# An attention layer's batches written out, landmarks reordered, and the order of a router phase changed

## The chip, the cores and the metric

One core of a Trainium2 chip runs the whole program. The metric is the device time of one execution in microseconds, as the median of several runs.

## What is computed

x is 8 batches (B) of 512 tokens with 256 features. Four layers are applied, each on a layer norm of x and added to it: a Nyström attention ("layer A"), a router with experts, a causal attention ("layer B"), and the same router and experts again.

```python
# layer A, 16 heads of 64; the landmarks q_l, k_l are means over 8 tokens
attn1 = softmax(q @ k_l.T); attn2 = softmax(q_l @ k_l.T); attn3 = softmax(q_l @ k.T)
z = attn2.T / (max(col sums) * max(row sums))     # the maxima over all batches and heads
for _ in range(6):
    az = attn2 @ z
    z = 0.25 * z @ (13 * I - az @ (15 * I - az @ (7 * I - az)))
out = attn1 @ z @ (attn3 @ v)
out = (out + conv13(out)) @ w_fc + b_fc           # 13 taps along the tokens, one filter per head
...
# router, per token
x = x + sigmoid(ln1 @ Wr) * (ln1 @ Wv) @ Wo;  state = ln1 @ Ws
h = ln2(x);  bids = conf(h) * capital_shares * difficulty(h) + h @ W_aff;  winner = argmax(bids)
expert 0, 1:  square(relu(h @ K)) @ V             # only for the tokens it won
expert 2:     (h @ W1 * sigmoid(state @ W2)) @ W3
```

## The kernel before

The program is a row of stages with a barrier between them, each a block in which TensorE, VectorE, ScalarE, GpSimd and SyncE have instruction lists of their own, ordered by hand and joined by semaphores. The eight PSUM banks are handed round by a list of fills in the order of use (`Fills`); `full`, `read` and `free` are the waits on them. Matrices in float32 are split into a high and a low part and multiplied in three passes; ScalarE makes the high part, VectorE (in layer A) or GpSimd (partly in the router) the low one (`second_part`). In the profile: landmarks 0 to about 105 us, layer A to 1041, router run 0 to 1303, its experts to 1508, layer B to 2065, router run 1 to 2309, its experts to the end.

**Landmarks** (`landmarks`, L160). For all batches it makes the landmark queries and keys (`pool` sums the tokens, `proj` projects them in two halves of four batches), the similarities attn2 (`sim`, the tile `a`) and their transposes (`aT`), and writes them to memory in HBM. SyncE's list is: landmarks of half 0, `a` and `aT` of batch 0, landmarks of half 1 (8 stores), then the loads for batch 0 (`load_a` 2, `load_landmarks` 4), then `store_a(1)` to `store_a(7)` (2 stores each). At the end VectorE takes the maxima of the sums (`lm_top`), GpSimd reduces them over the partitions (`partition_all_reduce`, L349), and VectorE makes the inverse bound. A barrier follows.

**Layer A** (`layer_a`, L512). One batch after the other. `rounds` (L589) runs batches 0 to 6 in a hardware loop on each engine, with waits on register values, each followed by a semaphore increment `core.met`; batch 7 is written out. The 20 steps of the matrix inverse (`w0`, then t, u, wz, six times) are put between the other work at places `mark(i)`; w0 of a batch stands at `mark(0)`, the start. On VectorE the first of them uses the inverse bound. At the end of a batch TensorE does: convolution of head pair 0 (`convolve`, L998), the product with v, convolution of pair 1, the four products fc (L1064), then it waits for their low parts (`g_lo`, L642), and adds up y over the pairs (L1080), with the convolution of pair j put ahead of the y product of pair j-1. Convolutions go through a ring of 2 tiles.

**Router** (`router`, L1145; 9 steps j = 0 to 8, and m = j-1). The first half of the work of batch j and the second half of that of batch m are in one step. The main items by engine:

- TensorE: R and V (L1718), turn of h (L1735), S, the router's product (L1799), U (W1), the turned logits, att (L1727), turn of x for j+1, W3 (L1727), rank (L1827).
- VectorE: gate, low part of h (L1356), in run 0 and in some steps the preparation of weights, `normalise(j+1)` (L1374, writes xq), `statistics(j+2)`, gt (L1496), logits and routing (L1409 to L1427), first sum (L1504), low part of x, second statistics, `add_third` (L1445), `place` (L1432, writes the positions of the tokens of batch m), second normalisation (L1528, writes the rows hq).
- GpSimd: `into_x(m)` (L1585), `deviations(j+1)` (L1555 to L1563; nine small operations in a chain, after which VectorE may normalise), low part of g, low part of t (L1568), `scatter(m-1)` (L1575), second deviation (L1604, L1606).

`scatter(n)` is four indirect writes which bring the rows hq of batch n to their positions in `scratch_rows`, from which the experts load them (L1889). Ahead of the steps VectorE waits for constants (L1456) before its first statistics; GpSimd clears a tile (`empty`), waits for the constants, and then does deviations 0 and 1. SyncE clears `scratch_rows` with nine transfers of that tile (L1309), and loads the raw W1 and W3 behind them (L1277; in run 0, where weights are prepared).

Of the kernel before, what the change touches and what calls it, by code (L numbers as in the profile page):

```python
# [113 lines left out]
class Core:  # L114


    def __init__(self, nc, ctx):
# [8 lines left out]
        self.waits_met = {  # L126
            e: ctx.enter_context(nc.semaphore(f"waits_met_{e}")) for e in ("pe", "act", "dve", "pool", "sp")
        }
# [12 lines left out]

    def met(self, eng, name):


        eng.sem_inc(self.waits_met[name], 1)
# [14 lines left out]
def landmarks(core, la, dram):  # L160
# [3 lines left out]
    with ExitStack() as ctx:  # L164
# [6 lines left out]
        xn_of = lambda b: ring[b % 2] if b else la.xn  # L171
        xsum = buf("lm_xsum", [P, CT, B * M])
        neg_max, row_sum, row_rcp = (buf(n, [P, B, NP]) for n in ("lm_neg_max", "lm_row_sum", "lm_row_rcp"))
        sums, top, top_all, bound = buf("lm_sums", [P, 2, B, NP]), buf("lm_top", [P, 2]), buf("lm_top_all", [P, 2]), buf("lm_bound", [P, 1])
# [3 lines left out]
        later = wv_raw.rearrange("p (b j m) -> p b j m", b=BATCHES_H, m=M)  # L178
        aT_of = lambda b: aT[:, b] if b < BATCHES_H else later[:, b - BATCHES_H]

        names = ("stats_done", "mv_done", "norm_steps", "xn_done", "max_done", "exp_done", "sum_done", "rcp_done", "a_done", "rows_summed",
                 "columns_summed", "top_done", "top_all_done", "bound_done", "zeroed", "eyes_done", "wv_hi", "wv_lo", "centred")
# [6 lines left out]
        work = [("pool", b) for b in range(BATCHES_H)]  # L189
        for i in range(PROJ):  # L190
            work += [("proj", 0, i)] + ([("pool", BATCHES_H + i // 2)] if i % 2 else [])
        work += [("sim", 0), ("proj", 1, 0), ("proj", 1, 1), ("sim", 1), ("proj", 1, 2), ("proj", 1, 3), ("sim", 2), ("proj", 1, 4), ("aT", 0),
                 ("proj", 1, 5), ("sim", 3), ("proj", 1, 6), ("aT", 1), ("proj", 1, 7)]
        for b in range(4, B):
            work += [("sim", b), ("aT", b - 2)]
        work += [("aT", B - 2), ("aT", B - 1)]
# [17 lines left out]
        with nc.Block() as block:  # L214

            @block.sync
            def _(sp):
# [32 lines left out]
                store_landmarks(1)  # L250
# [4 lines left out]
                for b in range(1, B):  # L255
                    store_a(b)
# [5 lines left out]
            def _(act):  # L262
                def centre(b):
                    act.wait_ge(s["norm_steps"], (b + 1) * NORM_STEPS)
                    if b >= 3:
                        act.wait_ge(*full("pool", b - 2))
# [32 lines left out]
                for i in range(PROJ):  # L299
                    project(0, i)  # L300
                    if i % 2 == 0:
                        if i:
                            take_sums(BATCHES_H + i // 2 - 1)
                        centre(BATCHES_H + i // 2)
                take_sums(B - 1)
                act.wait_ge(wv_loaded, 16)
                nc.scalar.activation(la.wv[0][:].rearrange("p k n -> p (k n)"), wv_raw, ACT.Copy).then_inc(s["wv_hi"], 1)
                for i in range(PROJ):
                    project(1, i)
                    if i % 2:  # L310
                        exponentials(i // 2)
                        if i >= 5:
                            take_turned((i - 5) // 2)
                for b in range(4, B):
                    exponentials(b)
                    take_turned(b - 2)
                take_turned(B - 2)
                take_turned(B - 1)

            @block.gpsimd  # L320
            def _(pool):
# [21 lines left out]
                pool.wait_ge(la.loaded, la.loads)  # L343
                g.tensor_tensor(la.band[:], la.band[:], la.centre[:].unsqueeze(1).to_broadcast([P, HA, BAND]), ALU.add).then_inc(s["centred"], 1)
                for b in range(B):
                    pool.wait_ge(s["rcp_done"], b + 1)
# [7 lines left out]
            def _(dve):  # L354
# [8 lines left out]
                dve.wait_ge(s["wv_hi"], 1)  # L363
                flat = [w[:].rearrange("p k n -> p (k n)") for w in la.wv]
                v.tensor_tensor(flat[1], wv_raw, flat[0].bitcast(F32), ALU.subtract).then_inc(s["wv_lo"], 1)

                for b in range(B + 5):
                    if b < B:
                        dve.wait_ge(*full("sim", b))
                        v.tensor_reduce(neg_max[:, b], grid(fl.data("sim", b)), AX_X, ALU.max, negate=True).then_inc(s["max_done"], 1)  # L370
                        dve.wait_ge(s["max_done"], b + 1)
                        v.tensor_tensor(a[:, b], grid(fl.data("sim", b)), spread(neg_max[:, b]), ALU.add).then_inc(fl.released("sim", b), 1)
                    if 1 <= b <= B:
                        c = b - 1
                        dve.wait_ge(s["exp_done"], c + 1)
                        v.tensor_reduce(row_sum[:, c], a[:, c], AX_X, ALU.add).then_inc(s["sum_done"], 1)
                        dve.wait_ge(s["sum_done"], c + 1)
                        v.reciprocal(row_rcp[:, c], row_sum[:, c]).then_inc(s["rcp_done"], 1)
                        dve.wait_ge(s["rcp_done"], c + 1)
# [2313 lines left out]
```

## Time and profile before

| | |
|---|---|
| median of 3 runs | 2524.63 us (2522.56 to 2524.73) |
| the profiled execution | 2525.91 us, its span 2524.1 us |
| mean granted clock of TensorE | 0.941 |
| busy: TensorE matmul, weight load | 2212.3 us (88%), 1799.4 us |
| busy: VectorE, ScalarE, GpSimd | 1459.8 us (58%), 1029.8 us, 682.2 us |

The execution's time includes some us around the span, in which nothing is recorded. Engines are PE (TensorE), PEld (its weight loads), DVE (VectorE), ACT (ScalarE), POOL (GpSimd), SP (SyncE). All times in rows are us from the span's start. Shares of the whole span are a mean over stages with different limits.

### The profile page before, as it was taken

Reading aid. Unit: us, or ns where it says so; the run is one execution under the profiler, and the core shown is the slowest. Engines: PE = TensorE matmul, PEld = TensorE weight load, DVE = VectorE, ACT = ScalarE, POOL = GpSimd, SP = SyncE. Lnnn points to the kernel's source line nnn. Section 1 sums busy time; section 2 is a strip of 40 time slices with the busy share of each in tenths; the row PEclk is TensorE's granted clock in tenths of the full one; section 3 lists DMA queues with packets and bytes.
Section 4 is the critical chain, followed back from the end, with each engine's and each line's share of the span. In section 5 each row is a group of like instructions: output and inputs, shape, how many; then the busy total and the mean of one; then the engine's idle time right before and its main releaser. Section 6 shows DMA issues by size and latency. Waiting matters only on the chain. (4 is left out here: it accounts for less than half of the span.)

```text
span 2524.1 us, 52175 instructions
## 1 busy us (share of the span) xinstructions
PE 2212.3 (88%) x19494; PEld 1799.4 (71%) x19494; DVE 1459.8 (58%) x3304; ACT 1029.8 (41%) x1986; POOL 682.2 (27%) x776
## 2 busy tenths in 40 slices
PE   7799999999999999699949983789999968895998
PEld 6678887888787888577749981455555536775998
DVE  2555554646374645288736653666666627874665
ACT  4333433333343333244415541355555544342554
POOL 3110110101010101156622232334334205662222
PEclk9899999999999999799979996899999988997999
DMA  6400000000000000312347756544444416112775
GB/s 212 138 10 10 10 10 10 10 10 18 2 18 2 18 2 1 103 38 88 129 166 227 225 159 153 93 82 78 77 78 84 72 59 208 43 43 92 217 240 139
DMA packets 155908, 212.85 MB, mean 84 GB/s; under 512 B 51656, under 2 KB 140000, under 8 KB 150368
## 3 DMA queue, kind: packets, MB, share of 16 engines
q1 hardware_dynamic: 142140, 191.38, 26.8%
q0 software_dynamic: 12864, 17.38, 4.1%
q8 instruction: 172, 2.82, 0.5%
q10 hardware_dynamic: 672, 0.79, 0.2%
q14 instruction: 60, 0.49, 0.1%
HBM read 141.80 MB, written 67.69 MB: 83 GB/s over the span
## 5 line engine op out<-in xcount | busy, mean ns | idle before, releaser
L2288 DVE TENSOR_REDUCE b_neg_max<-bank 128x1 f32<-128x512 f32 (+2 forms) x384 | 178.8, 506 | 140.6 <-PE bank L2521 138.3
L2411 ACT ACTIVATE b_probsT<-bank 128x512 f32<-128x512 f32 x320 | 183.2, 604 | 175.1 <-PE bank L2521 148.3
L2018 PE MATMUL bank<-e_hT_hi,k_rwkv 128*128 128x256 f32 x1088 | 215.0, 284 | 2.8 <-DVE e_hT_lo L1921 2.8
L2018 PEld LDWEIGHTS bank<-e_hT_hi,k_rwkv 128*128 128x128 f32 x1088 | 177.8, 192 | 3.6 <-DVE e_hT_lo L1921 3.6
L786 POOL TENSOR_TENSOR probs<-probs,rcp 128x512 f32<-128x512 f32 x64 | 66.7, 1043 | 395.3 <-DVE rcp L663 395.3
L2032 PE MATMUL bank<-v_rwkv_hi,e_hidden_hi 128*128 (+1 forms) x544 | 153.6, 282 | 0.0
L2032 PE MATMUL bank<-v_rwkv_hi,e_hidden_lo 128*128 (+1 forms) x544 | 153.6, 282 | 0.0
L2018 PE MATMUL bank<-e_hT_lo,k_rwkv 128*128 128x256 f32 x544 | 152.5, 280 | 0.0
L2032 PE MATMUL bank<-v_rwkv_lo,e_hidden_hi 128*128 (+1 forms) x544 | 152.0, 279 | 0.0
L1979 ACT ACTIVATE e_relu<-bank,k_bias 128x256 f32<-128x256 f32 x272 | 113.3, 469 | 73.6 <-PE bank L2018 62.4
L2521 PE MATMUL bank<-b_k_stacked,b_q_stacked 96*128 96x512 bf16 (+3 forms) x512 | 124.4, 304 | 0.0
L642 DVE TENSOR_TENSOR conv_lo<-bank,conv_hi 128x512 fp32r<-128x512 f32 x64 | 44.2, 691 | 136.6 <-ACT conv_hi L800 136.6
L2521 PE MATMUL bank<-b_q_stacked,b_k_stacked 99*128 99x512 bf16 (+3 forms) x512 | 122.0, 301 | 0.0
L955 PEld LDWEIGHTS bank<-pi_t,wz 64*64 64x64 f32 x3072 | 98.2, 135 | 31.7 <-issue 29.1
L955 PE MATMUL bank<-pi_t,wz 64*64 64x64 f32 x3072 | 111.1, 221 | 2.7 <-DVE pi_t L709 2.7
L1940 DVE TENSOR_TENSOR e_square<-e_relu 128x512 f32<-128x512 f32 x136 | 93.9, 691 | 24.6 <-ACT e_relu L1979 17.4
L768 POOL TENSOR_SCALAR a_rstd<-a_mv 128x4 f32<-128x4 f32 x7 | 1.6, 231 | 392.9 <-DVE a_mv L626 374.7
L2018 PEld LDWEIGHTS bank<-e_hT_lo,k_rwkv 128*128 128x128 f32 x544 | 104.6, 192 | 0.0
L2511 PE MATMUL bank<-masks,ident 128*128 128x128 bf16 x256 | 57.4, 224 | 52.0 <-DMA b_k_stacked<-scratch_b_parts 33.1
L1942 DVE TENSOR_TENSOR e_hidden_lo<-e_square,e_hidden_hi 128x512 fp32r<-128x512 f32 x136 | 94.1, 692 | 15.1 <-ACT e_hidden_hi L1983 0.8
L2032 PEld LDWEIGHTS bank<-v_rwkv_hi,e_hidden_lo 128*128 128x128 f32 x544 | 102.4, 188 | 0.0
L2032 PEld LDWEIGHTS bank<-v_rwkv_lo,e_hidden_hi 128*128 128x128 f32 x544 | 102.3, 188 | 0.0
(360 smaller groups left out, 6327.0 us busy)
## 6 DMA issues: line engine op xcount, KB each, us to landing
k_rwkv<-scratch_k SPq DMA_DIRECT2D x32, 2048.0 KB, 7.3
scratch_b_parts<-b_part SPq DMA_DIRECT2D x96, 128.0 KB, 2.1
b_q_stacked<-scratch_b_parts SPq DMA_DIRECT2D x96, 128.0 KB, 4.5
b_k_stacked<-scratch_b_parts SPq DMA_DIRECT2D x96, 128.0 KB, 4.4
e_rows<-scratch_rows SPq DMA_DIRECT2D x34, 258.0 KB, 7.6
scratch_rows<-f_hq SPq DMA_DIRECT2D x16, 516.0 KB, 7.9
x_tokens<-in_x_dram SPq DMA_DIRECT2D x8, 512.0 KB, 6.5
scratch_x_out<-x_tokens SPq DMA_DIRECT2D x8, 512.0 KB, 3.2
```

The lines of the kernel that those rows point to most:

```text
L642: nc.vector.tensor_tensor(lo, fills.data(*name)[:], hi.bitcast(F32), ALU.subtract).then_inc(fills.released(*name), 1)
L786: nc.gpsimd.tensor_tensor(probs, probs, spread(rcp1[:, f], NP), ALU.mult).then_inc(s["probs1_done"], 1)
L955: last = nc.tensor.matmul(data[h, j * M:(j + 1) * M], lhs[h, j], rhs[h, j], start=True, stop=True)
L1940: nc.vector.tensor_tensor(flat(sq[:, q % 2]), flat(r[:, q % 2]), flat(r[:, q % 2]), ALU.mult).then_inc(s["square_done"], 1)
L1942: nc.vector.tensor_tensor(flat(h2[1][:, q % SQ_RING]), flat(sq[:, q % 2]), flat(h2[0][:, q % SQ_RING]).bitcast(F32), ALU.subtract).then_in ...
L1979: nc.scalar.activation(r[:, q % 2, n], fl.data("h", q)[:, n * ROWS:(n + 1) * ROWS], ACT.Relu, bias=ff.k_bias[i % 2][:, 2 * c + n:2 * c + n ...
L2018: last = nc.tensor.matmul(data[:, half * ROWS:(half + 1) * ROWS], ff.k_part(i % 2, a)[:, k, at:at + P], hT[b][:, i % 2, k], start=n == 0, ...
L2032: last = nc.tensor.matmul(fl.data("e", i)[:, t * C:(t + 1) * C], h2[a][:, q % SQ_RING, half, t * P:(t + 1) * P], values[b], start=chunk == ...
L2288: last = nc.vector.tensor_reduce(neg_max[:, half % 2, t, head + e:head + e + 1], data[:, at:at + (t + 1) * P], AX_X, ALU.max, negate=True)
L2411: nc.scalar.activation(probsT[:, ring, u], fl.data("st", pair, u)[:], ACT.Exp, scale=DB ** -0.5).then_inc(fl.released("st", pair, u), 1)
L2511: nc.tensor.matmul(data[:, at:at + P], ident16[:], mask[:, 0:P], start=True, stop=False, skip_group_check=True)
L2521: last = nc.tensor.matmul(data[:, at:at + size], weights[:, tile:tile + P], moving[:, first:first + size], start=False, stop=True, skip_gr ...
```

## The change

**Landmarks.** Batches 4 to 7 are pooled after the first half of the projections instead of between its parts, similarities 0 to 3 are made before the second half, and two of the normalised tiles lie in a spare part of `a`. SyncE stores `a` of batches 1 and 2 before the landmarks of half 1, behind the loads for batch 0. The maxima, the all-reduce and the bound go to layer A (`la.sums` is kept), where GpSimd does the all-reduce ahead of its first batch.

**Layer A.** All eight batches are written out, with constants in the waits; `core.met` is gone. The ring of convolutions has 3 tiles, `convolve(2)` stands before the wait for fc's low parts, and each later convolution one y product earlier. In batch 0, w0 stands behind the fourth projection part, `("u", 1)`, instead of at the start, with the bound ahead of it.

**Router.** VectorE does statistics and the first normalisation before the constants, GpSimd its deviations 0 and 1 before clearing `empty`. In each step from j = 2 on GpSimd begins with `scatter(m-1)`. Steps 7 and 8 get an order of their own on all engines: in step 7 the routing stands before S and U, in step 8 the routing stands between U's halves, the positions and rank before gt and W3, and VectorE instead of GpSimd makes the last low part of t.

```diff
 # landmarks, SyncE
                 store_landmarks(0)
                 store_a(0)
-                store_landmarks(1)
                 sp.wait_ge(s["zeroed"], ZEROED)
                 sp.wait_ge(stored_first, 64)
                 la.load_a(sp, 0)
                 la.load_landmarks(sp, 0)
-                for b in range(1, B):
+                for b in range(1, 3):
+                    store_a(b)
+                store_landmarks(1)
+                for b in range(3, B):
                     store_a(b)
...
 # landmarks, order of the work
+        work = [("pool", b) for b in range(BATCHES_H)] + [("proj", 0, i) for i in range(PROJ)]
+        work += [("sim", 0), ("pool", 4), ("pool", 5), ("sim", 1), ("pool", 6), ("pool", 7), ("sim", 2), ("sim", 3)]
         for i in range(PROJ):
+            work += [("proj", 1, i)] + ([("aT", i // 2)] if i in (1, 3, 5) else [])
+        work += [("sim", 4), ("sim", 5), ("aT", 3), ("sim", 6), ("aT", 4), ("sim", 7), ("aT", 5), ("aT", 6), ("aT", 7)]
...
 # landmarks, GpSimd (now in layer A, ahead of the batches)
-                pool.wait_ge(s["top_done"], 2)
-                g.partition_all_reduce(top_all[:], top[:], P, MAX_ALL).then_inc(s["top_all_done"], 1)
...
 # layer A, every engine
-        def rounds(eng, batch, step):
-
-            with eng.Fori(0, B - 1) as it:
-                batch(it, False, lambda i: step(inverse_fills, it, i))
-            batch(B - 1, True, lambda i: step(inverse_fills, B - 1, i))
+        def rounds(batch, step):
+            for it in range(B):
+                batch(it, it == B - 1, lambda i: step(inverse_fills, it, i))
...
 # layer A, VectorE (TensorE and ScalarE alike)
                 def batch(it, last, mark):
-                    mark(0)
+                    if it:
+                        mark(0)
...
                             if (name, k) == ("u", 1):
+                                if it == 0:
+                                    inverse_bound()
+                                    mark(0)
                                 mark(1)
...
 # layer A, TensorE
+                    convolve(it, 2)
                     for j in range(1, NP + 1):
-                        if 2 <= j < NP:
-                            convolve(it, j)
+                        if 2 <= j < NP - 1:
+                            convolve(it, j + 1)
                         if j == 1:
                             for k in range(4):
                                 pe.wait_ge(*fills.read(it, "fc", k))
...
 # router, VectorE: ready((consts_loaded, CONSTS)) and what follows it now in constants()
+                if j == 0:
+                    constants()
...
+                if j == B - 1:
                     logits_of(m)
                     route(m)
+                    first_sum(j)
+                    second_statistics(j)
+                    gated_third(m)
+                    second_normalise(j)
                     add_third(m)
                     place(m)
+                elif j == B:
+                    logits_of(m)
+                    route(m)
+                    place(m)
+                    gated_third(m)
+                    last_third_lo()
+                    add_third(m)
...
 # router, GpSimd
-            g_.memset(empty, 0.0).then_inc(s["empty_done"], 1)
-            ready((consts_loaded, CONSTS), (s["empty_done"], 1))
-            g_.tensor_scalar(empty[:, :, ID_COL], ids[:], float(B * T), None, ALU.add).then_inc(s["empty_done"], 1)
...
             deviations(0)
             deviations(1)
+            g_.memset(empty, 0.0).then_inc(s["empty_done"], 1)
+            ready((consts_loaded, CONSTS), (s["empty_done"], 1))
+            g_.tensor_scalar(empty[:, :, ID_COL], ids[:], float(B * T), None, ALU.add).then_inc(s["empty_done"], 1)
             for j in range(B + 1):
                 m = j - 1
+                if j >= 2:
+                    scatter(m - 1)
                 if m >= 0:
                     ready((s["xn_done"], (m + 1) * TT), (s["xq_done"], (m + 1) * TT))
                     into_x(m)
...
-                if m >= 1:
-                    scatter(m - 1)
...
 # router, TensorE, last two steps
+                if j == B - 1:
+                    route()
+                    turn_logits()
+                    attention()
+                    to_features(("s", j), "WsW2", xT)
+                    to_features(("u", m), "W1", hT)
+                    third()
+                    rank()
+                elif j == B:
+                    route()
+                    to_features(("u", m), "W1", hT, (0,))
+                    turn_logits()
+                    to_features(("u", m), "W1", hT, (1,))
+                    rank()
+                    third()
```

## Rows read from the trace of the kernel before

**Rows 1.** Windows: stretch, length, busy us by engine, PE clock, DMA share, GB/s

```profile
106.00:1040.00 934.00, 894.37 (x9792) 757.13 (x9792) 506.66 (x1027) 340.60 (x656) 95.52 (x94) 0.97 0.04 10
...
2088.00:2274.00 186.00, 165.89 (x957) 135.09 (x955) 149.57 (x411) 78.33 (x139) 111.74 (x141) 0.97 0.27 91
```

**Rows 2.** Timeline of the landmarks' end: start, us, engine, line, [idle before <-releaser]

```profile
88.50 0.61 SPq L503 DMA_DIRECT2D a_in<-scratch_a  x1
...
101.50 0.46 SPq L234 DMA_DIRECT2D scratch_aT<-v_a  x1
...
105.85 0.37 PE L955 MATMUL bank<-at 64*64 64x64 f32 x2 [8.95 <-PEq L214]
```

**Rows 3.** Timeline of layer A's first operations on VectorE and GpSimd

```profile
110.27 0.41 DVE L626 BATCH_NORM_AGGREGATE a_mv<-a_stats 128x2 f32<-128x6 f32 x4
...
118.12 0.25 POOL L768 TENSOR_SCALAR a_rstd<-a_mv 128x4 f32<-128x4 f32 x1 [18.23 <-issue]
```

**Rows 4.** Waits in layer A: engine, line <- releaser: us, times, longest

```profile
PE bank L1080 <- DVE g_lo L642: 16.5, 8, 2.3
PE bank L955 <- issue: 14.8, 6, 2.7
```

**Rows 5.** Timeline of TensorE: a convolution, and the start of the written-out batch

```profile
321.82 1.15 PE L998 MATMUL bank<-band,probs 128*64 128x134 f32 x16
...
926.77 1.15 PE L955 MATMUL bank<-at 64*64 64x64 f32 x32
```

**Rows 6.** Timeline of the router's start, run 0 and (last row) run 1

```profile
1050.66 0.23 DVE L1456 CAST f_tri<-f_raw_tri 128x128 bf16<-128x128 f32 x1 [9.86 <-DMA shares<-in_capital_shares_dram]
...
1051.09 10.34 SPq L1309 DMA_DIRECT2D scratch_rows<-f_hq  x9
...
1075.65 0.50 PE L1741 MATMUL bank<-norms,raw 128*128 128x1 f32 x4
...
2079.96 0.23 DVE L1456 CAST f_tri<-f_raw_tri 128x128 bf16<-128x128 f32 x1 [14.08 <-DMA shares<-in_capital_shares_dram]
```

**Rows 7.** The loads of raw weights, line L1277, issue to landing

```profile
DMA to landing us min/median/max: 2.9/4.4/8.5
```

**Rows 8.** Timeline of one router step of run 1, GpSimd, VectorE and TensorE

```profile
2159.34 2.54 POOL L1585 TENSOR_TENSOR x_tokens<-x_tokens,f_x 128x512 f32<-128x512 f32 x2
...
2165.93 0.20 POOL L1563 TENSOR_TENSOR f_both<-f_rstd,f_rstd 128x4 f32<-128x4 f32 x1
...
2166.71 2.89 DVE L1374 TENSOR_SCALAR f_xq<-x_tokens,f_mv,f_both 128x256 f32<-128x256 f32 x4
...
2174.50 1.04 PE L1735 MATMUL bank<-ident,f_xq 128*128 128x128 f32 x8
...
2179.23 0.96 POOL L1575 DMA_INDIRECT scratch_rows<-f_hq,f_position  x1 [0.30 <-issue]
...
2184.18 0.16 DVE L1432 TENSOR_TENSOR f_position<-bank,f_down_by 128x4 uint32<-128x4 f32 x1 [0.22 <-DVE x_tokens L1445]
...
2185.13 2.13 DVE L1528 TENSOR_SCALAR f_hq<-f_x,f_mv,f_rstd 128x256 f32<-128x256 f32 x4 [0.22 <-DVE f_earlier L1435]
```

**Rows 9.** Timeline: positions of batch 0 and 5, run 0, then run 1

```profile
1114.24 0.16 DVE L1432 TENSOR_TENSOR f_position<-bank,f_down_by 128x4 uint32<-128x4 f32 x1 [0.23 <-DVE x_tokens L1445]
...
1245.54 0.16 DVE L1432 TENSOR_TENSOR f_position<-bank,f_down_by 128x4 uint32<-128x4 f32 x1 [0.23 <-DVE x_tokens L1445]
...
2135.66 0.16 DVE L1432 TENSOR_TENSOR f_position<-bank,f_down_by 128x4 uint32<-128x4 f32 x1 [0.22 <-DVE x_tokens L1445]
...
2256.02 0.16 DVE L1432 TENSOR_TENSOR f_position<-bank,f_down_by 128x4 uint32<-128x4 f32 x1 [0.22 <-DVE x_tokens L1445]
```

**Rows 10.** Waits from 1245.7 to 1303, the end of router run 0

```profile
DVE f_gt L1496 <- PE bank L1718: 6.3, 3, 5.1
...
DVE f_hq L1528 <- DMA scratch_rows<-f_hq,f_position: 5.0, 1, 5.0
```

**Rows 11.** Timeline of TensorE at the start of router run 1

```profile
2087.71 1.97 PE L1735 MATMUL bank<-ident,f_xq 128*128 128x128 f32 x8 [22.55 <-DVE f_xq L1374]
```

More of the change, by code:

```diff
@@ new lines, in columns @@
+                def columns(b):
+                    dve.wait_ge(*read("aT", b))
+                    v.tensor_reduce(la.sums[:, 1, b], aT_of(b), AX_X, ALU.add).then_inc(s["columns_summed"], 1)
+                for half in range(2):
+                    first = half * BATCHES_H
+                    for b in range(first, first + BATCHES_H):
+                        shift(b)
+                        if b > first:
+                            rows(b - 1)
+                    rows(first + BATCHES_H - 1)
+                    if half == 0:
+                        dve.wait_ge(s["wv_hi"], 1)
+                        flat = [w[:].rearrange("p k n -> p (k n)") for w in la.wv]
+                        v.tensor_tensor(flat[1], wv_raw, flat[0].bitcast(F32), ALU.subtract).then_inc(s["wv_lo"], 1)
+                        for b in range(3):
+                            columns(b)
@@ L507 @@
 RESTORE = 2
+CONV_RING = 3
 INVERSE_STEPS = [("w0",)] + [
@@ L598, in _ @@
             def _(sp):
-                def reached(semaphore, value):
-                    sp.wait_ge(semaphore, value)
-                    core.met(sp, "sp")
-                with sp.Fori(0, B - 1) as it:
+                for it in range(B - 1):
                     for k in range(4):
-                        reached(*fills.full(it, "g", k))
+                        sp.wait_ge(*fills.full(it, "g", k))
                     la.load_landmarks(sp, it + 1)
                     for g in range(GROUPS):
-                        reached(*inverse_fills.full(it, "w", RESTORE, g))
+                        sp.wait_ge(*inverse_fills.full(it, "w", RESTORE, g))
                     la.load_a(sp, it + 1)
@@ L760, in _ @@
                 dve.sem_inc(s["xn_done"], TT)
-                rounds(dve, batch, step)
+                rounds(batch, step)
             @block.gpsimd
@@ L876, in batch @@
                         first_part(it, "c", j)
-                rounds(act, batch, step)
+                rounds(batch, step)
             @block.tensor
@@ L883, in begin_in @@
                     pe.wait_ge(*fl.free(it, *name))
-                    core.met(pe, "pe")
                     return fl.data(*name)
@@ L939, in values3 @@
                     pe.wait_ge(*fills.read(it, "e3T", j))
-                    core.met(pe, "pe")
                     for t in range(TT):
@@ L1085, in batch @@
                                 last.then_inc(fills.filled("y", t // 2), 1)
-                rounds(pe, batch, step)
+                rounds(batch, step)
 RT = 2
@@ L1489, in _ @@
                     statistics(j + 2)
-                if m >= 0:
-                    if m == 0 and prepares:
-                        ready(read("middle"))
-                    ready((s["t_lo"], m * CT))
-                    for k in range(CT):
-                        ready(full("u", m, k), (s["gate2_done"], m * CT + k + 1))
-                        nc.vector.scalar_tensor_tensor(out=gt[:, k], in0=fl.data("u", m, k)[:], scalar=bias_of("W1", k), in1=gate2[:, m % 2, k],
-                                                       op0=ALU.add, op1=ALU.mult).then_inc(fl.released("u", m, k), 1)
+                if j == 0:
+                    constants()
@@ L1498, in _ @@
+                if m == 0 and prepares:
+                    ready(read("middle"))
+                if j == B - 1:
                     logits_of(m)
                     route(m)
-                if j < B:
-                    ready((s["xn_done"], (j + 1) * TT), (s["x1_added"], j * 2))
-                    for k in range(2):
-                        ready(full("att", j, k))
-                        nc.vector.tensor_tensor(x1[:, 2 * k:2 * k + 2, :], xn[:, 2 * k:2 * k + 2, :],
-                                                fl.data("att", j, k)[:].rearrange("p (t c) -> p t c", c=C), ALU.add).then_inc(
-                            fl.released("att", j, k), 1)
```

365 lines of the change are left out of this document (205 added, 160 removed).

## The prediction

> **What bounds the kernel now.** I read the stages first, by windows: in the attention stage TensorE is busy 894 of 934 us and VectorE 507, so what is worth anything there is a gap on TensorE; in the steps of the router stage TensorE has 166 and VectorE 150 of 186 us, near enough that a chain through three engines can set the step [rows 1]. Then, for each edited place, the timeline of the engine that waits and the table of waits. The reader is to see four things. The landmark stage ends in SyncE's queue: the last transfer is issued at 101.5, TensorE starts at 105.85 after 8.95 idle [rows 2]. In layer A two waits of TensorE stand out: 16.5 us over 8 for the last part of the projection, and 14.8 over 6 that nothing releases [rows 4]. The router's first operation waits for constants, 9.9 us in run 0, 14.1 in run 1 [rows 6]. And in a router step VectorE hardly waits between two positions, while GpSimd's nine small operations end only 0.6 us before VectorE's normalisation begins (2165.93+0.20 against 2166.71) [rows 8].
>
> **Landmarks.** The work itself isn't shortened; its parts change places. What ends the stage is SyncE's queue: 6 loads and 14 stores of `a` from 88.50 to 101.96, 20 transfers of 0.67 us [rows 2]. After, 10 of them (6 loads, stores of 1 and 2) stand ahead of the half-1 landmark stores, so 6.7 us less is left behind those. I take −6.7 for the barrier; the bounds are 0 (the turned `aT` of the last batch is computed as late as before and its store must follow) and −9, the whole idle time. The maximum, GpSimd's all-reduce and the bound move behind the barrier. There w0, with t0 and u0 behind it on TensorE, ScalarE and VectorE, waits for the bound. Price of the all-reduce: from below nothing. From above, by the nearest rows: GpSimd's next ordinary operation after the all-reduce began at 118.12, though its input was there at 110.68, 7.4 us [rows 3]. I take the long one, since here too GpSimd changes over between its ordinary operations and this one; w0 was moved behind the fourth projection part of u, some 5 to 6 us into the batch, so 1.8 (0 to 4) is left over. Landmarks with this: −5 (−8 to +2).
>
> **Layer A.** Loop written out: the 14.8 us over 6 [rows 4] are the back edges. The last batch is already written out, and it starts at 926.77 with no idle time before it [rows 5]: −14.8, and that comparison is why I take all of it. Engines fall idle at these places, and two stretches at half clock follow them: −2.5 (0 to −5). The semaphore increments behind dynamic waits (`core.met`) leave TensorE's queue: −1.5 (0 to −3). By the Trainium skill ("Advanced Engine Details and Errata", Control Flow Timing) a compare-and-branch takes about 108 ns, by which six edges would give 0.6 us, not 14.8. The row shows 2.4 a time, which sides with "Runtime: NRT & Kernel Launch" (Instruction fetch mechanics) of the same skill, where a taken branch out of the window waits for a fetch; the sum needs neither.
> The convolution one ahead: `convolve(2)` now stands before the wait for fc's low part, 16.5 us over 8, 2.06 each [rows 4]; a convolution takes 1.15 [rows 5]. It fills the wait and the rest stays: −1.15 a batch, −9.2; from below 0 (the ring's third tile is not what is waited for), from above −16.5. The order c, y, c, y with one more in hand also removes small waits for ScalarE: within the above. Sum for layer A: −14.8−2.5−1.5−9.2 = −28; I take −27.5.
>
> **Router, start.** Run 0: VectorE's statistics needn't wait for the constants, and could start 9.9 us earlier. But GpSimd's memset comes behind its deviations, so the nine clears, issued 1051.09 for 10.3 us, come some 2 us later, and the raw W1, which is issued behind them and took up to 8.5 us to land, was needed at 1075.65 [rows 6, 7]: 1061.4+2+8.5 is 1071.9, plus its rounding, so no more than 3 us can be used. −2 (0 to −9.9). Run 1 has no raw weights to wait for: −14 (−9 to −14.1) [rows 6]. Together −16.
>
> **Router steps j = 2 to 6, each run.** GpSimd's order was x, deviations, low parts of g and t, indirect writes. Now the writes for the positions that VectorE has just written stand first. An indirect write takes 0.96+0.30 us, four of them 5.0. Behind them on GpSimd: into_x 2.54 and deviations, together 2159.34 to 2166.13 = 6.8. Behind these waits VectorE's normalise(j+1) and all that follows on VectorE to the next position: 2166.71 to 2184.34 = 17.6 [rows 8]. This closes a loop: 5.0+6.8+17.6 = 29.4 us a step. Before, run 1 took 2135.66 to 2256.02 = 120.4 for five steps, 24.1 each; run 0 131.3, 26.3 each, VectorE preparing weights in it [rows 9], which now fits the new wait of 5.3. The writes were hidden before, at the end of GpSimd's step, where it then waited anyway. +5×5.3 = +26.5 in run 1, 147−131.3 = +15.6 in run 0: +42. Bounds: 28.6 a step, if VectorE's wait for the sigmoid vanishes in the new one (−8 in all); 30.4, if the writes take longer beside VectorE (+10).
>
> **Router, last two steps.** In j = 8 VectorE waited for u on TensorE, 6.3 us over 3, and for a landing of writes 5.0, the latter in run 0 only [rows 10]. Routing before u and the position before the rest save of the first some 5; that GpSimd writes earlier in step 7 saves some 3 of the second, W3 being next: −5 in run 1, −8 in run 0 (−6 to −18 together).
>
> Experts and the second attention have no edits. **Sum:** −5−27.5−16+42−13 = −19.5. The profiled run took 2525.9, of which 2524.1 is the span, and the median is 1.3 below it; against the profiled run 2506.4, against the median 2505.
>
> **Rivals.**
> (a) As worked out: 2505, its own range 2493 to 2518. For it: each term has a row.
> (b) The writes don't hold VectorE: GpSimd has room elsewhere, or the deviations come early enough. Then +42 is gone: 2463. Against: 0.6 us of slack [rows 8].
> (c) VectorE's normalisation of hq, 2.13 us, begins 0.8 us after the position [rows 8], just as GpSimd starts its writes, and these wait until it is done: +2.1 × 10 steps = +21, 2526. The Trainium skill ("SBUF — State Buffer", the trap called "DVE blocks DMA") says that GpSimd can't write descriptors while VectorE runs a two-port operation. Before, the writes lay beside VectorE's small routing operations; no row shows them beside hq.
> (d) The other side: the clock. TensorE has 21.5 us of work in a step [rows 1], so a step of 29.4 leaves it idle 7.9 instead of 2.6. After a long idle time the same eight turns took 1.97 instead of 1.04 us [rows 8, 11], which is 1.2 instead of 2.4 GHz. If that sets in at every step, part of att, xT and w3 lies on VectorE's chain: at 4 us a step 10 steps are +40, 2545. It decides from 2.5 us a step on; below it TensorE's 7.9 us hide it.
> (e) Layer A doesn't gain: the instructions of eight written-out batches arrive as late as after a branch. +17 to +19: 2523. Against: batch 7.
> (f) More is gained in layer A (all 16.5) and in the tails: 2490.
>
> **How the numbers follow.** A no-change reading of this kernel is within 0.2%, 5 us. Chances: (a) 0.57, (b) 0.07, (c) 0.10, (d) 0.09, (e) 0.06, (f) 0.11. Faster by over 0.2% (below 2519.6): (a), (b), (f) and a little of (c): 0.77. Same (to 2529.7): most of (c) and (e), 0.12; slower 0.11. Range 2486 to 2529: it leaves out (b) and (d), 0.16, and holds the others.
>
> **What would show it.** Gaps "issue" on TensorE's L955 gone; its wait for g_lo at the y products 0.9 a time; TensorE in layer A from about 101. In steps 2 to 6 position to position 29.4 and VectorE's normalise released by GpSimd's f_both, with some 5 us idle. Run 1's first statistics at the stage's start. I am wrong if normalise isn't waiting (b), if indirect writes last over 1.3 us (c), if the eight turns take 1.97 in the middle of a run (d), or if "issue" gaps appear within layer A (e).

## The result, and the profile after

The changed kernel took 2512.61 us (median of 5 runs, 2505.70 to 2516.89) against 2524.63 (5 runs, 2517.81 to 2526.98): a ratio of 0.9954, with a 95% interval of 0.9932 to 0.9977, so 12 us or 0.5% less. The forecast was 2505 and 20 less. The profiled execution took 2516.89 us, with a span of 2514.7. That profiled execution is the slowest of its five, and runs of one program scatter by 10 to 20 us, so the sizes below are read stage by stage from the two profiles. Milestones are the first matmul of layer A, the first statistics of a router run (of the kernel before: the end of the stage ahead, 9.9 us earlier in run 0 and 13.9 in run 1), the position of batch 0, that of batch 5, and the experts' first load.

| stage | before | after | measured | forecast |
|---|---|---|---|---|
| landmarks, to the first matmul of layer A | 105.85 | 105.88 | 0.0 | -6.7 |
| layer A | 935.2 | 888.2 | -47.0 | -27.5, and +1.8 for the bound |
| run 0, start to position 0 | 73.1 | 75.4 | +2.3 | -2 |
| run 0, steps 2 to 6 | 131.3 | 154.9 | +23.6 | +15.6 |
| run 0, position 5 to the experts | 57.6 | 53.0 | -4.6 | -8 |
| experts and layer B | 763.2 | 767.3 | +4.1 | 0 |
| run 1, start to position 0 | 69.4 | 55.6 | -13.8 | -14 |
| run 1, steps 2 to 6 | 120.4 | 148.2 | +27.8 | +26.5 |
| run 1, position 5 to the experts | 53.2 | 52.8 | -0.4 | -5 |
| experts | 214.8 | 213.5 | -1.3 | 0 |

The sum is -9.4, the difference of the two spans, but for rounding. The total came near the forecast because misses of both signs met: layer A gave 21 us more; the landmarks (7), the tails (8), run 0's start (4) and the steps (9) gave 28 less, and the stages without an edit are 3 longer. How far one stage scatters with its code unchanged is seen in the profiles of the experiments below, which share most of the changed kernel: layer A took 879.1 to 891.5 us, the experts and layer B 756.2 to 767.3, and the start of run 0 72.9 to 75.4.

The answer to [rows 1]: busy time in layer A and in the router steps of run 1 (stretch, length, busy us of PE, PEld, DVE, ACT, POOL, clock, DMA share, GB/s).

```profile
106.00:994.00 888.00, 877.13 (x9792) 744.29 (x9792) 502.39 (x1030) 340.13 (x656) 96.06 (x95) 0.99 0.04 10
2100.00:2248.00 148.00, 117.94 (x640) 97.10 (x639) 102.71 (x293) 49.80 (x91) 82.08 (x105) 0.91 0.11 36
```

The same 9792 matmuls now fill 877 of 888 us, but they are also 17 us shorter in sum than the 894 of [rows 1], and the clock rose from 0.97 to 0.99. In the router steps it is the reverse: TensorE idles 30 of 148 us.

The answer to [rows 4], TensorE's waits in layer A, of which the 14.8 us at the back edges (the jumps to the loop's start) have gone and the wait ahead of the y products fell from 16.5 to 4.7 us:

```profile
PE bank L1084 <- issue: 4.7, 8, 0.6
```

The answers to [rows 8] and [rows 9]: in run 1 VectorE in the step from 2190 on and GpSimd in the next, which is alike, then the positions of batches 0 and 5 in both runs.

```profile
2190.10 0.16 DVE L1441 TENSOR_TENSOR f_position<-bank,f_down_by 128x4 uint32<-128x4 f32 x1 [0.22 <-DVE x_tokens L1454]
...
2195.97 1.29 DVE L1365 TENSOR_TENSOR f_hT_lo<-bank,f_hT_hi 128x512 fp32r<-128x512 f32 x2 [1.18 <-ACT f_hT_hi L1663]
2202.28 1.46 DVE L1383 TENSOR_SCALAR f_xq<-x_tokens,f_mv,f_both 128x256 f32<-128x256 f32 x1 [5.03 <-POOL f_both L1605]
...
2220.46 1.10 POOL L1617 DMA_INDIRECT scratch_rows<-f_hq,f_position  x1 [1.01 <-DVE f_position L1441]
...
2224.41 0.96 POOL L1617 DMA_INDIRECT scratch_rows<-f_hq,f_position  x1 [0.30 <-issue]
2225.39 2.54 POOL L1624 TENSOR_TENSOR x_tokens<-x_tokens,f_x 128x512 f32<-128x512 f32 x2
...
2231.95 0.20 POOL L1605 TENSOR_TENSOR f_both<-f_rstd,f_rstd 128x4 f32<-128x4 f32 x1
...
1069.47 0.16 DVE L1441 TENSOR_TENSOR f_position<-bank,f_down_by 128x4 uint32<-128x4 f32 x1 [0.22 <-DVE x_tokens L1454]
1224.38 0.16 DVE L1441 TENSOR_TENSOR f_position<-bank,f_down_by 128x4 uint32<-128x4 f32 x1 [0.22 <-DVE x_tokens L1454]
2100.23 0.16 DVE L1441 TENSOR_TENSOR f_position<-bank,f_down_by 128x4 uint32<-128x4 f32 x1 [0.22 <-DVE x_tokens L1454]
...
2248.38 0.16 DVE L1441 TENSOR_TENSOR f_position<-bank,f_down_by 128x4 uint32<-128x4 f32 x1 [0.22 <-DVE x_tokens L1454]
```

This is the forecast loop. VectorE's normalisation now waits 5.03 us (5.0 to 6.1 in the five steps) for the last of GpSimd's nine small operations, and GpSimd's list runs without a gap from the first write (0.3 us after the position's end) to f_both: 4.9 us of writes, then 2.54 and 4.2. Position to position is 29.9.

The answer to [rows 2], SyncE's queue and TensorE's start at the landmarks' end:

```profile
84.46 0.32 SPq L223 DMA_DIRECT2D scratch_aT<-aT  x1
84.89 0.56 SPq L216 DMA_DIRECT2D scratch_ql<-ql  x1
...
101.25 0.32 SPq L223 DMA_DIRECT2D scratch_aT<-v_a  x1
...
105.88 0.47 PE L1015 MATMUL bank<-ident,a_xn 128*128 128x128 f32 x1 [5.29 <-DVEq L765]
```

The half-1 landmark stores begin 6 us later than before (78.89 there), and so the queue ends where it ended. But it is no longer what sets the end. In the kernel before, TensorE had been idle for 8.95 us, since 96.9, and the last store was issued 4.6 us after that. Now TensorE's last transposes end at 100.6, 5.29 us before the next stage, and their store follows at 101.25: the stage ends with its own work.

### The profile page after: what moved, and what is told of

It reads as the page before. It is cut to its first block and busy times, and to the rows that moved or that the text cites. A ratio compares the mean times of both kernels' runs of the same rounds, so it can differ in the third digit from the quotient of the medians.

```text
span 2514.7 us, 49191 instructions
## 1 busy us (share of the span) xinstructions
PE 2228.7 (89%) x19494; PEld 1820.6 (72%) x19494; DVE 1463.7 (58%) x3308; ACT 1030.8 (41%) x1986; POOL 683.4 (27%) x772
## 5 line engine op out<-in xcount | busy, mean ns | idle before, releaser
L960 PEld LDWEIGHTS bank<-pi_t,wz 64*64 64x64 f32 x3072 | 97.2, 134 | 32.6 <-issue 23.1
L2035 DVE TENSOR_TENSOR e_hidden_lo<-e_square,e_hidden_hi 128x512 fp32r<-128x512 f32 x136 | 94.1, 692 | 14.8 <-DVE e_square L2033 0.5
L2125 PEld LDWEIGHTS bank<-v_rwkv_hi,e_hidden_hi 128*128 128x128 f32 x544 | 102.2, 188 | 0.0
```

What stands on the lines that cost most here:

```text
L960: last = nc.tensor.matmul(data[h, j * M:(j + 1) * M], lhs[h, j], rhs[h, j], start=True, stop=True)
L2035: nc.vector.tensor_tensor(flat(h2[1][:, q % SQ_RING]), flat(sq[:, q % 2]), flat(h2[0][:, q % SQ_RING]).bitcast(F32), ALU.subtract).then_in ...
L2125: last = nc.tensor.matmul(fl.data("e", i)[:, t * C:(t + 1) * C], h2[a][:, q % SQ_RING, half, t * P:(t + 1) * P], values[b], start=chunk == ...
```

## The experiments

Times below are compared with runs of the kernel before that stand beside them on the same chip, and by the same milestones.

**Writes back at their old place.** The changed kernel with one part undone:

```diff
-                if j >= 2:
+                if j >= B - 1:
                     scatter(m - 1)
...
                         second_part(gt, tT, "t_hi", "t_lo", m)
+                    if m >= 1:
+                        scatter(m - 1)
                     second_deviation(j)
```

> The changed kernel with one part undone: in router steps 2 to 6 GpSimd issues scatter(m-1) after its two low parts, as in the kernel before; steps 7 and 8 as changed. Theory (the writes stand on the loop position, writes, into_x, deviations, normalise, position): steps fall back from 29.9 to about 24.3 us in run 1 and from 31 to about 26.5 in run 0, some 50 us less in all, 2462. Rival (the steps are long because VectorE or TensorE got other work or a lower clock in them, and the writes only lie there): steps stay near 30, time 2505 to 2515.

2454.12 us (4 runs, 2444.79 to 2459.39), ratio 0.9721 (0.9674 to 0.9769). The same VectorE rows of this kernel:

```profile
1072.20 0.16 DVE L1441 TENSOR_TENSOR f_position<-bank,f_down_by 128x4 uint32<-128x4 f32 x1 [0.22 <-DVE x_tokens L1454]
1203.49 0.16 DVE L1441 TENSOR_TENSOR f_position<-bank,f_down_by 128x4 uint32<-128x4 f32 x1 [0.22 <-DVE x_tokens L1454]
2068.28 0.16 DVE L1441 TENSOR_TENSOR f_position<-bank,f_down_by 128x4 uint32<-128x4 f32 x1 [0.22 <-DVE x_tokens L1454]
...
2189.07 0.16 DVE L1441 TENSOR_TENSOR f_position<-bank,f_down_by 128x4 uint32<-128x4 f32 x1 [0.22 <-DVE x_tokens L1454]
```

131.3 and 120.8 us for five steps, the lengths of the kernel before. By these rows the place of four instructions in GpSimd's list costs 23.6 and 27.4, together 51 us, and it hid most of what the rest of the change gives. The medians differ by 58; of the other 7, the experts and layer B, which are the same in both, give more than all: 756.2 us here, 767.3 there.

**The writes first, alone, in the kernel before.** The reverse edit.

> The kernel before with one part of the change alone: GpSimd issues scatter(m-1) first in every router step from 2 on. Theory: run 1 from position 0 to position 5 goes from 120.4 to about 148, run 0 from 131.3 to about 155 (there the preparation of weights on VectorE also meets GpSimd's small operations and lengthens them, 0.2 to 1.2 and 1.0 to 1.9 us); total 2570 to 2578. Rival (the indirect writes wait for VectorE's hq beside them): a write beside hq takes over 1.3 us and the sum is over 20 us more than that.

2564.19 us (2 runs), ratio 1.0169 (1.0112 to 1.0225). Positions 0 to 5: 1113.97 to 1268.95 = 155.0 in run 0, 2149.52 to 2297.59 = 148.1 in run 1, as in the changed kernel:

```profile
2149.52 0.16 DVE L1432 TENSOR_TENSOR f_position<-bank,f_down_by 128x4 uint32<-128x4 f32 x1 [0.22 <-DVE x_tokens L1445]
...
2297.59 0.16 DVE L1432 TENSOR_TENSOR f_position<-bank,f_down_by 128x4 uint32<-128x4 f32 x1 [0.22 <-DVE x_tokens L1445]
```

The kernel is slower by 43 us with this edit alone; the steps need nothing of the rest of the change to become 51 us longer. The end of run 0 became shorter with it: position 5 to the experts took 52.0 us, against 57.6. So the earlier writes, without any new order of steps 7 and 8, already give all of what the changed kernel gains there (53.0). The rival of writes held behind VectorE's hq fell: hq runs beside them, and in the changed kernel all 64 writes took 957/963/1309 ns (least, median, most), as 954/960/1307 before. The first of a step's four takes 1.10 to 1.11 us in both kernels, beside hq or not.

**The preparation of weights in run 0.** Forecast +15.6 for run 0's steps, measured +23.6. In the changed kernel, at step 5 of run 0 (position 3 to 4), VectorE's preparation lies in the wait for GpSimd and beside its small operations:

```profile
1170.47 3.93 DVE L1394 SCALAR_TENSOR_TENSOR v_rwkv_lo<-raw,v_rwkv_hi 128x1024 fp32r<-128x1024 f32 x2
1178.23 3.36 DVE L1383 TENSOR_SCALAR f_xq<-x_tokens,f_mv,f_both 128x256 f32<-128x256 f32 x4 [3.83 <-POOL f_both L1605]
...
1172.13 1.22 POOL L1597 TENSOR_SCALAR f_var<-f_mv 128x4 f32<-128x4 f32 x1
1173.43 1.88 POOL L1598 TENSOR_TENSOR f_rstd<-f_var,neg_half 128x4 f32<-128x4 f32 x1
```

The two GpSimd operations take 0.23 and 1.04 in steps without a preparation. All four steps of run 0 that have one beside GpSimd's chain show this, by 1.9, 0.9, 1.8 and 1.8 us; that is 6.4 of the 6.8 us by which run 0's five steps are longer than run 1's. So I moved the preparation of steps 4 and 5:

```diff
                 m = j - 1
+                if prepares and j >= 5:
+                    prepare(j - 1)
...
-                if prepares:
+                if prepares and j < 4:
                     prepare(j)
```

> The changed kernel with VectorE's preparation of the V weights (two operations of 1.97 us, in steps 4 and 5 of run 0) moved to the beginning of the next step, beside the indirect writes instead of beside GpSimd's small operations. Theory (it is this overlap that stretches GpSimd's small operations by 1.8 us): steps 4 and 5 (positions 2 to 3, 3 to 4) fall from 31.75 to 29.9; steps 5 and 6, which get it at their beginning, don't grow. Rival (the preparation itself lengthens the step, wherever it stands): steps 5 and 6 grow by what step 4 loses.

2502.15 us (8 runs, 2491.16 to 2512.11), ratio 0.9921 (0.9893 to 0.9948).

```profile
1134.28 0.16 DVE L1441 TENSOR_TENSOR f_position<-bank,f_down_by 128x4 uint32<-128x4 f32 x1 [0.22 <-DVE x_tokens L1454]
1164.29 0.16 DVE L1441 TENSOR_TENSOR f_position<-bank,f_down_by 128x4 uint32<-128x4 f32 x1 [0.22 <-DVE x_tokens L1454]
1194.36 0.16 DVE L1441 TENSOR_TENSOR f_position<-bank,f_down_by 128x4 uint32<-128x4 f32 x1 [0.22 <-DVE x_tokens L1454]
```

Steps 4 and 5 take 30.0 and 30.1 instead of 31.75 each, and the two GpSimd operations 0.24 and 1.05 again; step 6 is as before (28.5 against 28.4). The theory held: work put into a wait of VectorE lengthened the chain that VectorE waited for. The five steps together gained only 2.4 us (152.5 against 154.9), as step 3, whose preparation stayed, met more of the chain this time and took 31.9 instead of 31.0. The medians differ by 10 us; the rest of that is not the edit's, the experts and layer B alone took 5 us less. The Trainium skill ("SBUF — State Buffer", Who interferes with whom) has a VectorE instruction with two SBUF inputs contend with a GpSimd one that reads SBUF; this preparation has two such inputs, and the rows agree.

**Layer A written out, without and with the increments.** In the kernel before, `with eng.Fori(0, B - 1)` becomes a loop over 8 batches at build time, all else of layer A and the landmarks kept. In the first of three kernels every `core.met` is deleted, in the second all are kept, in the third only TensorE's are deleted.

> The kernel before with layer A's eight batches written out and the semaphore increments behind dynamic waits (core.met) deleted; ring of 2, order of the convolutions, w0 and the landmarks as before. Theory (back edge 2.4 us a time, and the increments stand in TensorE's queue ahead of matmuls it could already start, some 2 to 3 us a batch): a batch goes from 116.5 to 111, layer A 38 us shorter, 2486. Rival (only the back edges count, as forecast): 18 us, 2506. Rival (the gain beyond the edges is the convolutions'): as the second.

> As written_out, but with core.met kept behind the same waits. Theory (the increments cost 2 to 3 us a batch): a batch of 113.5 to 114, like the last batch of the kernel before (113.6), 2504 to 2508. Rival (waits on registers are what cost, not the increments): 111 a batch, 2486, as written_out.

> Batches of layer A written out as in written_out_met, with the increments core.met kept on VectorE, ScalarE, GpSimd and SyncE, and deleted on TensorE alone. Theory (an increment costs because it stands in TensorE's own queue, and the small gaps it makes bring half-clock stretches with them): batches of 112 to 112.5, as without any. Rival (the increments delay VectorE's and ScalarE's releases, on which TensorE waits): 115 to 116.5, as with all.

| kernel | us, median | ratio (interval) | layer A, us | of it at 1.2 GHz, after its start | instructions |
|---|---|---|---|---|---|
| loop, increments (before) | 2524.63 | | 935.2 | 44 | 52175 |
| written out, increments | 2519.06 (10 runs) | 0.9992 (0.9967 to 1.0016) | 931.5 | 71 | 50499 |
| written out, none on TensorE | 2503.86 (8 runs) | 0.9933 (0.9914 to 0.9952) | 908.3 | 34 | 49803 |
| written out, none | 2486.17 (4 runs) | 0.9857 (0.9817 to 0.9898) | 897.6 | 20 | 49197 |
| as changed (ring of 3, w0 later) | 2512.61 | 0.9954 | 888.2 | 20 | 49191 |

The stretches of layer A in the second, third and fourth of these kernels:

```profile
106.00:1037.00 931.00, 903.68 (x9792) 765.44 (x9792) 506.38 (x1028) 340.36 (x656) 95.53 (x94) 0.96 0.04 9
```

```profile
107.00:1015.00 908.00, 886.81 (x9792) 750.76 (x9792) 505.63 (x1028) 339.89 (x656) 95.54 (x94) 0.98 0.04 10
```

```profile
105.00:1002.00 897.00, 879.49 (x9792) 745.88 (x9792) 501.38 (x1028) 339.97 (x656) 95.54 (x94) 0.99 0.04 10
```

Writing the loop out gave nothing clear of the scatter by itself: 3.7 us in the profiles, 2 in the medians, with an interval that holds no change. The 1302 increments are worth 33.9 us in the profiles and 32.9 in the medians. How they divide is less sure: TensorE's 696 (50499 less 49803) have 23.2 in the profiles and 15.2 in the medians, which is 22 to 33 ns each with what follows from them, and the 606 of the other engines 10.7 and 17.7. They don't show as idle time: busy time falls by 17 and 7 us.

Most of it is the clock. With all increments 71 us of layer A ran at 1.2 GHz, 34 without TensorE's, 20 without any. What this costs is seen in batches of one and the same code, which took 109.2, 110.8 or 112.3 us in the changed kernel with 0, 3.4 or 6.8 us of them at 1.2 GHz, so 0.45 us for each us at 1.2 GHz. By this estimate the clock is some 17 of TensorE's 23.2 us, and the increments themselves some 9 ns each. Why more of the stage runs at 1.2 GHz with them isn't shown.

Of the expectations, that of the kernel without increments held (2486.17 for 2486, though a batch took 112.2 and not 111). With all increments kept I expected 113.5 to 114 a batch, and it was 116.4. The 2.4 us of the back edges were gone, but the batch from 223.25 to 339.90 had 10.2 us at 1.2 GHz, the one from 225.99 to 342.10 in the loop 3.4. Why these stretches come without the back edges stays open. With TensorE's deleted a batch took 113.5, between the theory (112 to 112.5) and the rival (115 to 116.5): the larger part is TensorE's own, and some comes by way of the other engines. A loop without increments would complete the square, and wasn't tried.

The ring of 3 and the convolution one ahead: 897.6 to 888.2, -9.4, against -9.2 forecast, with the stall of w0 in it. The same layer A took 879.1 to 891.5 us in other profiles, with 0 us at 1.2 GHz in the shortest; but these two have 20 us each, so the clock doesn't enter their difference. The wait itself gives about the same size, -8.7. It was 13.4 us in the kernel written out without increments, and is 4.7 in the changed one:

```profile
PE bank L1056 <- issue: 13.4, 8, 1.7
```

**SyncE's order in the landmarks.** First alone in the kernel before, then undone in the changed one (the stores of batches 1 and 2 behind `store_landmarks(1)`).

> The kernel before with SyncE's new order in the landmark stage alone (loads for batch 0 and the stores of batches 1 and 2 ahead of the half-1 landmark stores). Theory as forecast (SyncE's queue sets the end, ten transfers go ahead of it): TensorE's first matmul of layer A at about 99, from 105.85. Rival (the stores of batch 2 wait for a transpose that is finished only at 81.2, and hold the landmark stores behind them): 102 to 104.

> The changed kernel with the stores of batches 1 and 2 in the landmark stage put back behind the half-1 landmark stores. Theory (the stage now ends with its own work: the last transpose leaves TensorE at 100.6 and its store can't be issued before 101.2): the first matmul of layer A stays at 105.9. Rival (SyncE's queue, held from 79.7 to 84.5 by the store of batch 2, sets the end): 101 to 103.

The first: 2523.53 us (8 runs), ratio 0.9997 (0.9977 to 1.0017). Its queue and TensorE's start:

```profile
82.95 0.33 SPq L234 DMA_DIRECT2D scratch_aT<-aT  x1
83.39 0.60 SPq L227 DMA_DIRECT2D scratch_ql<-ql  x1
...
99.57 0.46 SPq L234 DMA_DIRECT2D scratch_aT<-v_a  x1
...
104.41 0.37 PE L957 MATMUL bank<-at 64*64 64x64 f32 x2 [7.95 <-PEq L214]
```

TensorE starts 1.4 us earlier, not 6.7. That is near the rival (102 to 104): the store of batch 2 waits for its transpose until 82.9, so the landmark stores behind it begin 4.5 us later than before, and the ten transfers behind those take 0.81 us each instead of 0.67. The second: 2507.66 us (4 runs), ratio 0.9928 (0.9888 to 0.9969), layer A's first matmul at 106.92, 1.0 later than in the changed kernel.

```profile
83.52 0.56 SPq L216 DMA_DIRECT2D scratch_ql<-ql  x1
...
102.11 0.42 SPq L223 DMA_DIRECT2D scratch_aT<-v_a  x1
...
106.92 1.97 PE L1013 MATMUL bank<-ident,a_xn 128*128 128x128 f32 x8 [5.47 <-DVEq L763]
```

Both of its expectations missed, the first by less. Even with nothing before them the half-1 landmark stores can't begin ahead of 83.5: in the changed order the projections of half 1 end at 83.3, in the old at 78.2. The new order of SyncE gains some 1 us in either kernel, little beyond the scatter: TensorE started at 105.2 to 107.2 in the five profiles with the old landmark stage, and at 105.4 to 106.3 in the six with the new one. What ate it lies in the new order of TensorE's work, in which pools and similarities stand ahead of half 1. TensorE ran at 1.2 GHz from 46.5 to 63.6; in the kernel before, the same stretch has a granted clock of 0.80. As an estimate, 0.30 of 17.1 us is the 5.1 us by which the projections end later; no run separates the clock from the order.

**The raw weights ahead of the clears.** The writes at their old place, and in run 0

```diff
+            if prepares:
+                load_raw(3)
+                load_raw(4)
             sp.wait_ge(s["empty_done"], 2)
             for i in range(CLEARS):
```

> As late_writes, with the loads of the raw W1 and W3 issued ahead of the nine clears in router run 0. Theory (run 0's start ends with the landing of W1 behind the clears, and TensorE runs at 1.2 GHz after that wait): first statistics to position 0 of run 0 goes from 75.3 to 64 to 68 us. Rival (it ends with VectorE's and ScalarE's preparation of the weights): less than 3 us.

2451.49 us (2 runs), ratio 0.9727 (0.9640 to 0.9814). First statistics 985.45, position 0 at 1050.57: 65.1 instead of 75.3, as the theory has it. Steps 2 to 6 of run 0 took 134.0 us here and 131.3 there, so 7 of the 10 are left at position 5; the medians, of two and four runs, differ by 3 and can't show it. In the changed kernel the row was:

```profile
1026.64 1.83 PE L1807 MATMUL bank<-norms,raw 128*128 128x1 f32 x8 [8.44 <-DMA raw<-in_W_dram]
```

W1 lands 32.6 us into the stage; the forecast had 30.8 for it, against 34.5 before. After 8.44 us of idle time these eight matmuls take 1.83 us, where they took 0.95 before (four of them 0.50 [rows 6]), and the next product runs at 1.2 GHz too. From these matmuls to the attention product it is 9.5 us, against 5.4 before, which turned the 2 us won into 2.3 lost. In two other profiles with this same start (`prepare_moved`, `late_step7`) W1 came at 31.0, as forecast, and the start took 72.9.

**Step 7 in its old order.**

> As late_writes, with step 7 in the order of the kernel before on all engines and step 8 as changed. Theory (the new order of step 7 lets TensorE idle ahead of the attention product and costs what the new step 8 saves): position 5 to the experts' first load from 53.2 to some 47.5 us in run 1, and some 5 less in run 0. Rival (step 7's order is worth its 3 us or nothing): 52 to 56.

2459.71 us (2 runs), ratio 0.9760 (0.9712 to 0.9807), not better than the 2454.12 without it. Position 5 to the experts' load took 50.3 us in run 1 (53.2 with the new order) and 56.3 in run 0 (52.8). Neither expectation holds for both runs. Step 7 alone falls from 29 to 22.1 us, but step 8 takes 14.9 and 21.0 instead of 11.1.

**The best of it.** The changed kernel with the writes at their old place, the raw loads ahead, and the preparation moved:

> The best combination so far: the changed kernel with the indirect writes back at their old place in steps 2 to 6, the raw loads ahead of the clears, and the V weights prepared at the beginning of the next step. By the stages of the runs so far (-50 for the writes, -10 for the raw loads, and up to -4 for the preparation, if it now lies in VectorE's waits and not in its chain): 2445 to 2452, the ratio to the kernel before 0.970 to 0.974. Rival (the preparation lies on VectorE's chain in either place): as late_raw, 2448 to 2456.

2442.98 us (5 runs, 2437.18 to 2445.37), ratio 0.9684 (0.9662 to 0.9707): 3.2% faster than the kernel before and some 70 us faster than the changed one. Run 0 from position 0 to 5 took 133.9 us, as long as the 134.0 of the kernel with the raw loads alone: steps 4 and 5 fell by 3.2 and 0.7, step 6 grew by 3.7. With the writes at their old place VectorE has no wait for the preparation to leave, and the rival held. The median is 2 us below what was expected and 8 below the same kernel without the move; these few runs don't tell that from scatter.

## Why the prediction was right or wrong

**The range and the sign held; the sum held by cancellation.** It said -19.5 and the median moved by -12.0.

- *Landmarks, -6.7 at the barrier.* Failed. The step was that the queue's length behind the loads sets the end and that the work ahead of it comes at the same time. The half-1 projections came 5.1 us later, the last transposes 3.7, and the stage now ends with them. The prediction had named this end, the last `aT` as late as before, as its bound of 0. The queue's order is worth some 1 us.
- *Bound behind the barrier, +1.8.* About right: TensorE waits 1.52 us once, for the product behind w0, and not more.
- *Loop written out, -14.8, -2.5 for the clock, -1.5 for the increments.* The sum, -18.8, was half of the -37.6 measured, and its parts were wrong the other way round: edges -3.7, which the medians don't tell from nothing, and increments -33.9. The row of 14.8 us was real, and so was the last batch without it; what I didn't weigh was that an instruction on TensorE's queue costs time which appears as matmul time, in a view where TensorE was busy 96%, and that with the increments more of the stage ran at 1.2 GHz (71 us against 20). The comparison with the last batch, from which I took all of 14.8, missed this: the edges' gaps went, and time at 1.2 GHz took their place. The mis-sized terms are the increments and, the other way, the edges.
- *Convolution one ahead, -9.2.* Right, -9.4, and the wait fell by 8.7.
- *Router start, run 1, -14.* Right, -13.8. *Run 0, -2:* the mechanism was right, W1 behind the clears; the size missed by the time at 1.2 GHz after the wait and by a landing 1.8 us later than forecast: +2.3, and -0.2 in two other profiles.
- *Steps, +26.5 in run 1.* Right, +27.8: a loop of 29.9 instead of 29.4, of which 0.3 is the start of the first write after the position. VectorE's normalisation takes 3.37 us in the loop instead of 2.89, which the sum hadn't either. *Run 0, +15.6:* mis-sized, +23.6. I said that the preparation fits the new wait of 5.3 us. It fits VectorE, but stretches the GpSimd chain that ends this wait, by 0.9 to 1.9 us in four of the five steps.
- *Tails, -5 and -8.* Failed: measured -0.4 and -4.6. Of the two terms, the earlier writes were worth more than the 3 us forecast (5.6 in run 0 when alone), and the new order of steps 7 and 8, priced at 5, gained nothing in either run: with the writes first, the old order took 52.0 and 53.4 us from position 5 to the experts, the new one 53.0 and 52.8. In step 8 the position does come early, 11.1 us after that of step 7; step 7 became longer, 29.1 instead of 22.1. From the order of the lists, its S and U stand behind the attention product, and that behind the writes and into_x on GpSimd:

```profile
2258.77 0.58 PE L1793 MATMUL bank<-wo_ff_hi,f_gT_hi 128*128 128x256 f32 x1 [0.49 <-POOL f_gT_lo L1610]
2259.15 0.41 PE L1793 MATMUL bank<-wo_ff_lo,f_gT_hi 128*128 128x256 f32 x1
```

These take 0.41 us, not 0.28, and the granted clock in step 7 was 0.82, against 0.95 before: rival (d), the clock, was real here, in the tails and at run 0's start. In the steps' sum it wasn't, as 29.9 and the forecast 29.4 show, although the clock there was 0.91. How much of step 7 is the clock and how much the order, no run separates.

Rival (b) is excluded by the two experiments on the writes, (c) by the writes' durations. (e) as a whole is excluded by layer A's 47 us; but of the loop alone, written out with its increments, it would have been nearly right, 3.7 us and not 14.8, if not for its reason, as no "issue" gap appeared there. (f) foresaw more gain in layer A, but from the waits and not from the increments.

## What to carry to other kernels

Before an item is moved to the head of an engine's list, ask which chain passes through the items it now stands before: here four writes of 1.26 us, hidden at the list's end, cost about 5 us a step at its head. Instructions that do nothing but count belong to the cost of the engine that is busy, even where no wait shows. And a wait isn't a free place for another engine's work when that work uses what the awaited one needs.

## What the runs showed of the hardware

A semaphore increment in TensorE's list, behind a wait, cost 22 to 33 ns on the mean over 696 of them (15.2 us in the medians, 23.2 in the profiles), with the clock that came with it. Batches of one and the same code took 109.2, 110.8 or 112.3 us, with 0, 3.4 or 6.8 us at 1.2 GHz in them (six batches in a row took 109.2 in the kernel with the raw loads ahead, whose layer A was 9 us shorter than the changed kernel's). No wait of TensorE in these batches was longer than 1.5 us. VectorE's preparation (two SBUF inputs, 3.93 us for two) stretched GpSimd operations of 0.23 and 1.04 us to 1.22 and 1.88. Indirect writes of GpSimd beside VectorE's normalisation took 0.96 us, the first of four 1.10, as elsewhere; the Trainium skill ("SBUF — State Buffer", the trap "DVE blocks DMA") lets a two-port operation of VectorE hold them up, and no run here shows that it did.
